# Two-layer cross-attention: ctx's high part split by ScalarE, GpSimd's low parts reordered

### Which function is being tuned?

```python
# layer 0, per sample; conv is a 1x1 convolution over the 256 channels
g, phi = conv(g_w, ctx), conv(phi_w, ctx)          # 128 x 512 each
theta = conv(theta_w, x)
y = (theta.T @ phi / 512) @ g.T                    # computed as theta.T @ (phi @ g.T)
x1 = batchnorm(conv(w_w, y.T)) + x
# layer 1, per sample: 16 heads of 32
a = layernorm(ctx) * gamma + beta
Q, K, V = x1 @ Wq.T, a @ Wk.T, a @ Wv.T
o = softmax(Q @ K.T * 32**-0.5 + mask) @ V
out = x1 + tanh(gate) * (o @ Wo.T)
```

### What was edited?

In the turns with all three samples, ctx's high part goes from GpSimd to ScalarE, behind `exp_sums(5)`, and GpSimd takes ctx's low part ahead of x's low part. VectorE makes `maximum(0)` and `maximum(1)` ahead of its two copies of Q, and `phi_g_out` one maximum earlier. TensorE runs `scores(0)` ahead of the last `attend`. In the first turn VectorE makes both parts of ctx, GpSimd takes four copies of K from ScalarE, ten V products go between the first scores, and ScalarE's table load and its split of `wo` come later. In the last turn twelve output products go behind scores 13 and 14.

```diff
@@ GpSimd
-            def c_high(s):
-                after(pool, c_in, s, 16)
-                after(pool, V_full, s, 0)
-                pool.tensor_tensor(cs[:, 0, :], cin[:, :, :].rearrange("p k n -> p (k n)"),
-                                   zero[:, :].to_broadcast([P, KC * N]), ALU.add).then_inc(cH_done[0], 1)
...
-                    elif half == 1:
+                    elif half == 1 and cb is not None:
                         after(pool, k_moved[0], nb, 4)
...
                     cut_low(2)
+                    for j in range(4):
+                        k_move(1, j)
+                    after(pool, k_moved[1], nb, 4)
                     make_rstd(pb)
+                    x_high(pb)
+                    x_low(pb)
                     cut_low(3)
...
+                if pb is not None and cb is not None:
+                    x_high(pb)
+                    c_low(pb)
+                    x_low(pb)
                 if pb is not None:
-                    x_high(pb)
-                    x_low(pb)
-                    c_high(pb)
-                    c_low(pb)
                     phi_g_parts(pb)
@@ ScalarE
+            def c_high(s):
+                after(act, c_in, s, 16)
+                after(act, V_full, s, 0)
+                act.activation(cs[:, 0, :], cin[:, :, :].rearrange("p k n -> p (k n)"), ACT.Copy).then_inc(cH_done[0], 1)
...
-            act.preload_act_table_set("natural_log_exp_and_others")
             first_normalise()
...
                         cut_high(2)
+                        act.preload_act_table_set("natural_log_exp_and_others")
...
                     q_high(1)
-                    if not attends:
-                        for j in range(4):
-                            k_move(1, j)
                     for j in range(2 if attends else 4):
                         q_move(1, j)
...
-                    if not attends:
-                        cut_high(3)
-                        values(0)
-                        values(1)
                     for n in range(8):
                         exp_sums(n)
-                        if attends and n == 3:
+                        if n == 3:
                             values(0)
+                        if attends and pb is not None and n == 5:
+                            c_high(pb)
+                        if not attends and n == 4:
+                            cut_high(3)
                     log_sums(0)
-                    if attends:
-                        values(1)
+                    values(1)
@@ VectorE
+            def c_high(s):
+                after(dve, V_full, s, 0)
+                dve.tensor_copy(cs[:, 0, :], cin[:, :, :].rearrange("p k n -> p (k n)")).then_inc(cH_done[0], 1)
+
+            def c_low(s):
+                after(dve, cH_done, s, 1)
+                dve.tensor_tensor(cs[:, 1, :], cin[:, :, :].rearrange("p k n -> p (k n)"),
+                                  cs[:, 0, :].bitcast(F32), ALU.subtract).then_inc(cL_done[0], 1)
...
                     q_low(1)
+                if pb is not None and not attends:
+                    stats(pb)
+                    normalise(pb)
+                if projects:
+                    maximum(0)
+                    maximum(1)
                     if attends:
                         q_move(1, 2)
                         q_move(1, 3)
-                if pb is not None and not attends:
-                    stats(pb)
-                    normalise(pb)
-                if projects:
-                    maximum(0)
-                    maximum(1)
                 if attends:
                     out_low(1)
                 if projects:
-                    for n in range(2, 9):
+                    for n in range(2, 7):
                         maximum(n)
+                if pb is not None and not attends:
+                    c_high(pb)
+                if projects:
+                    maximum(7)
+                if pb is not None and not attends:
+                    c_low(pb)
+                if projects:
+                    maximum(8)
...
                     shifts(nb, 0)
+                if pb is not None:
+                    phi_g_out(pb, 0)
+                if projects:
                     maximum(11)
                 if pb is not None:
-                    phi_g_out(pb, 0)
+                    phi_g_out(pb, 1)
                 if projects:
                     maximum(12)
                     shift_rows(nb, 0)
-                if pb is not None:
-                    phi_g_out(pb, 1)
-                if projects:
                     maximum(13)
@@ TensorE
                         attend(ATTEND_AT.index(k))
+                    if not projects and k in (13, 14):
+                        o_matmuls(12 * (k - 13), 12 * (k - 13) + 6)
...
-                    v_matmuls(0, 4 if attends else 24)
-                if attends and projects:
-                    attend(G - 1)
+                    v_matmuls(0, 4 if attends else 14)
...
                     scores(n)
+                    if attends and n == 0:
+                        attend(G - 1)
                     if attends and n < 5:
                         v_matmuls(4 * n + 4, 4 * n + 8)
+                    if not attends and n < 5:
+                        v_matmuls(2 * n + 14, 2 * n + 16)
...
-                    for half in range(2):
-                        for i in range(KC):
-                            o_matmuls(12 * i + 6 * half, 12 * i + 6 * half + 6)
+                    for i in range(KC):
+                        o_matmuls(12 * i + 6, 12 * i + 12)
```

More of the change, by code:

```diff
@@ L932, in turn @@
                     q_low(1)
-                    if attends:
-                        q_move(1, 2)
-                        q_move(1, 3)
                 if pb is not None and not attends:
@@ L941, in turn @@
                     maximum(1)
+                    if attends:
+                        q_move(1, 2)
+                        q_move(1, 3)
                 if attends:
@@ L956, in turn @@
                     shifts(nb, 0)
-                    maximum(11)
                 if pb is not None:
@@ L960, in turn @@
                 if projects:
-                    maximum(12)
-                    shift_rows(nb, 0)
+                    maximum(11)
                 if pb is not None:
@@ L965, in turn @@
                 if projects:
+                    maximum(12)
+                    shift_rows(nb, 0)
                     maximum(13)
```

### What does the profiler show before the change?

The page is one execution under the profiler, slowest core; times in us unless marked ns, Lnnn a source line. Parts: engine busy times, 40 slices in busy tenths (PEclk is TensorE's granted clock), DMA queues, the critical chain, the costliest instruction groups (busy, mean ns, idle before and its releaser), DMA issues.

```text
span 800.0 us, 17363 instructions
## 1 busy us (share of the span) xinstructions
PE 750.5 (94%) x5482; PEld 644.2 (81%) x5482; DVE 527.3 (66%) x1007; ACT 591.6 (74%) x1661; POOL 365.4 (46%) x270
## 2 busy tenths in 40 slices
PE   7958999999999999999999999999999999999987
PEld 7947888788888878888787888878888887888875
DVE  6656675686767667575776767668566766857371
ACT  6775786867768676776768778676777768678793
POOL 1463562745346264543736356264543736355310
PEclk9968999999999999999999999999999999999998
DMA  7530423224131331513224141332413233141220
GB/s 246 134 80 29 106 64 93 61 68 118 54 99 34 111 74 58 128 53 80 53 80 105 54 106 35 109 69 64 122 54 83 50 94 91 54 118 41 59 77 28
DMA packets 33686, 64.72 MB, mean 81 GB/s; under 512 B 7410, under 2 KB 9090, under 8 KB 31618
## 3 DMA queue, kind: packets, MB, share of 16 engines
q1 hardware_dynamic: 33666, 64.46, 29.7%
HBM read 21.90 MB, written 8.40 MB: 38 GB/s over the span
## 4 chain that ended last, share of the span: by engine, by line
PE 73%; POOL 10%; issue 7%; ACT 6%; DVE 3%; DMA 1%; ACTq 0%; DVEq 0%; SPq 0%; POOLq 0%
PE D L997 22%; PE C L997 20%; PE ST L1160 7%; PE PV L1185 6%; PE E L997 6%; POOL gp L407 5%; PE ST L1122 3%; PE D L1122 3%; POOL gp L403 3%; PE PV L1053 3%; PE C L1004 2%; ACT pt L537 2%; DVE pg L729 1%; ACT xs L568 1%; ACT D L549 1%
## 5 line engine op out<-in xcount | busy, mean ns | idle before, releaser
L429 POOL TENSOR_TENSOR kst<-ks,zero 32x512 fp32r<-32x512 f32 x120 | 124.7, 1039 | 167.8 <-PE ST L1160 156.1
L537 ACT ACTIVATE pt<-ST 128x512 f32<-128x512 f32 x248 | 139.6, 598 | 76.9 <-PE ST L1160 73.5
L549 ACT ACTIVATE ST<-ST,nmx 128x256 f32<-128x256 f32 x256 | 114.7, 454 | 35.9 <-DVE nmx L887 35.9
L549 ACT ACTIVATE D<-D,nmx 128x256 f32<-128x256 f32 x256 | 115.9, 465 | 20.5 <-DVE nmx L887 20.5
L887 DVE TENSOR_REDUCE nmx<-D 128x2 f32<-128x512 f32 x128 | 86.2, 684 | 46.5 <-PE D L1122 46.5
L887 DVE TENSOR_REDUCE nmx<-ST 128x2 f32<-128x512 f32 x128 | 86.5, 685 | 29.5 <-PE ST L1122 29.2
L997 PE MATMUL C<-wv,cs 128*128 128x512 f32 x384 | 104.0, 395 | 0.0
L1160 PE MATMUL ST<-qst,kst 99*128 99x256 f32 x496 | 101.1, 298 | 3.0 <-issue 1.5
L997 PE MATMUL D<-xs,wq 128*128 128x256 f32 x768 | 101.4, 282 | 0.0
L997 PE MATMUL D<-cs,wk 128*128 128x256 f32 x768 | 100.2, 281 | 0.0
L997 PE MATMUL E<-wo,os_ 128*128 128x512 f32 x360 | 99.2, 397 | 0.4 <-DVE res L898 0.4
(11 more groups left out here) (135 smaller groups left out, 1369.9 us busy)
## 6 DMA issues: line engine op xcount, KB each, us to landing
cin<-ctx SPq DMA_DIRECT2D x16, 512.0 KB, 3.5
xin<-x SPq DMA_DIRECT2D x16, 512.0 KB, 3.7
kst<-ks SPq DMA_DIRECT2D x128, 64.0 KB
kst<-kst SPq DMA_DIRECT2D x32, 256.0 KB
qst<-gp SPq DMA_DIRECT2D x128, 64.0 KB
qst<-qst SPq DMA_DIRECT2D x32, 256.0 KB
out<-res SPq DMA_DIRECT2D x15, 512.0 KB, 3.0
pt<-wkT SPq DMA_DIRECT2D x1, 1024.0 KB, 7.1
```

The lines of the kernel that those rows point to most:

```text
L429: pool.tensor_tensor(kst[0:DH, n:n + 2, :], ks[DH * j:DH * j + DH, 0, 2 * half:2 * half + 2, :].bitcast(F32), zero[DH * j:DH * j + DH, :]. ...
L537: act.activation(pt[:, k % 8, :], TB[k % len(TB)][:, :], ACT.Exp).then_inc(exp_done[0], 1)
L549: last = act.activation(half_bank, half_bank, ACT.Exp, bias=nmx[:, t, n:n + 1], accum_out=esum[:, t, n:n + 1])
```

### How long did it take before?

| | before |
|---|---|
| median of 3 runs | 802.52 us |
| profiled execution, own time | 801.81 us |
| its span | 800.0 us |
| granted TensorE clock, mean | 0.963 of full speed |
| TensorE busy | 750.5 us (94%) |
| ScalarE busy | 591.6 us (74%) |
| VectorE busy | 527.3 us (66%) |
| GpSimd busy | 365.4 us (46%) |

### Did it help?

Change in run time: +3.2%.

| | before | after |
|---|---|---|
| median | 802.72 us | 829.09 us (822.41 to 833.97, 4 runs) |
| ratio | 1 | 1.0324 (1.0244 to 1.0404) |
| profiled execution, own time | 801.81 us | 831.65 us |
| its span | 800.0 us | 829.6 us |
| granted TensorE clock, mean | 0.963 | 0.963 |

A forecast was written before the change was run, and what follows sets the result against it. TensorE, busy in 94% of the span, was taken to bound the kernel. From 802.5 us, 20 us for later ctx splits in 14 turns less 7 us at first and last turn gave 815.5, predicted as 815 us, range 785 to 829.

The forecast's parts named there:

- The chain of the argument: Loop turn: second scores delay copies, third maximum, row sums, ScalarE's copy, GpSimd's low part and phi_g; +20 us over 14 turns.
- its first link: VectorE's second maximum waits for the second scores, ending at 430.12; the two copies and out's low part follow.
- the size of the delay: Per loop turn: third maximum 1.2 us later, GpSimd's low part of ctx ending 1.4 us later, +20 us over 14 turns.
- the two copies: VectorE's copies of Q, behind the second maximum and ahead of the third, priced at 2.07 us.
- the forecast start: VectorE's copies of Q were to begin at about 430.8, behind second scores ending at 430.12.
- The first and last turn: Shorter waits in the first turn and twelve o products among the last scores: 7 us gained together.
- The way to the other side: Copies under 2.07 us or row sums running ahead split ctx in time: about 773 us; chance of faster 0.27.

### Why the prediction had the direction right and the size too small

The prediction was 815 us, slower, with a range of 785 to 829; the kernel took 829.09 us, at the upper edge. That it lies just at the edge is luck: the four runs go from 822.41 to 833.97 us, with a mean TensorE clock of 0.977 and 0.957, and the prediction had no term for the clock.

**The cause.** The change puts VectorE's two copies of Q behind the first two maxima, and so the third maximum and all later row sums start 2.15 us later in a turn; and it puts ctx's high part on ScalarE behind six of these sums, so that GpSimd's low part and phi_g inherit the delay. phi_g starts 2.48 us later, and at the full clock a turn takes 48.65 us in place of 46.52, 14 times. Each part costs by itself, and together they cost more than their sum. With VectorE's order put back alone the kernel took 783.9 us; with ctx's high part put back on GpSimd alone, 783.4 us; with both put back, 767.0 us. Counted from 767.0, each part alone costs 16 to 17 us and the two together 62 us. The turns at full clock are 46.75, 46.67, 45.53 and, with both parts, 48.65 us: in 14 turns that is 16 to 17 us for each part and 44 us for the two. The other 18 us of the 62 are TensorE's clock, which falls to about half behind phi_g in 10 of the 14 turns of the changed kernel and in no loop turn of the other three.

**The chain of the argument** (second scores, then two copies and the low part of out, then the third maximum, then the sums, ScalarE's copy, GpSimd's low part, phi_g) is what the trace shows step by step, but for its first link: the end of the copies is set by GpSimd and not by the second scores.

**The step that failed is the size of the delay.** The prediction had the third maximum 1.2 us late and phi_g 1.4 us late, for 20 us in 14 turns. Measured: 2.15 and 2.48 us, and 2.13 us a turn at full clock after the 0.3 us or so that the turn gets back behind phi_g, so 14 x 2.13 = 30 us. The term that was too small is the two copies. They were priced at the 2.07 us that they took before, counted from the second scores, where these stood before. In the changed kernel the second copy starts beside GpSimd's x high part and ends 0.28 us after it, wherever it began (its row, from the changed kernel's timeline; x high ends at 439.82).

```profile
438.01 2.09 DVE L879 CAST qst<-gp 32x512 fp32r<-32x512 f32 x1
```

The pair took 2.54 us, and it began 0.47 us later than forecast, because the second scores come 4.01 us behind the last transposed scores of the turn, before 3.54. That second delay is no cause of its own: with TensorE's last attend put back ahead of the first scores, the second scores stood at 3.54 us again, the copies took 3.01 us, and the third maximum started at 8.35 us behind the same mark, as in the changed kernel. So the copies' price from the forecast start is 3.01 us, 0.94 more than 2.07, and 1.2 + 0.94 is 2.14 us. With x's high part moved away the pair took 0.86 us and the kernel 813.1 us. The Trainium skill ("SBUF — State Buffer", section "SBUF: two separate sides") states that VectorE and GpSimd share a pair of ports under an exclusive lock: a GpSimd instruction, or a VectorE instruction of certain kinds, holds it from start to end, and the other blocks. The trace agrees for the copies, with 0.42 us for a copy almost alone and 2.09 us beside an instruction of 1.89. VectorE's low part of out was not held: in the kernel before it took 0.69 us beside the same GpSimd instruction, as it did with GpSimd idle.

**The first and last turn** were put at 7 us of gain. The attention of the first sample starts at 58.80 us in place of 66.93, 8.1 us earlier, and the last turn is 0.3 us shorter: right.

**The way to the other side** that was named, copies faster than 2.07 us or row sums that run ahead, did not come: behind the maxima the copies were slower, and ScalarE waited 2.87 us for the third maximum.

**What the sum left out is TensorE's clock.** In the measured change it is the smaller part: the falls cost about 14 us in the loop turns before (9 of 1.6 us) and 19 after (10 of 1.5 to 2.6). 802.5 + 30 - 8 + 5 is 829 us. It moved the experiments much: of the 45 us that VectorE's old order brings, 14 x 1.9 = 27 us is turn length at full clock, and the other 18 us is falls that no longer come. With TensorE's last attend put back ahead of the first scores, the turn up to phi_g was as long as in the changed kernel and the time 844.6 us, because the clock fell in every turn. Why a turn keeps the clock where its neighbour loses it, with waits of the same length, stays open.

### What carries over to other kernels?

When work is moved ahead of a queue of copies, ask what the copies delay in turn: the first maximum came 2.1 us earlier, but the copies behind the first two held fourteen more maxima by 2.15 us. Price a moved VectorE copy by what GpSimd does at its new place, not by its old row. And before an engine gets work put into a chain of sums that others wait for, check what the chain's delay will do to it: made by ScalarE and not by GpSimd, ctx's high part cost 17 us with the sums in time (783.9 against 767.0 us, VectorE's copies ahead of the maxima) and 46 us with the sums late (829.1 against 783.4). Compare turns as well as times: in the kernel before, the same move (with ctx's low part ahead of x's on GpSimd) left the time as it was (801.7 against 802.4 us), though a turn at full clock grew by 0.35 us, because the clock fell in fewer turns.

### What did the runs show of the hardware?

A VectorE copy of 32x512 float32 from SBUF to SBUF took 0.42 us with GpSimd almost idle, 1.0 us on average beside GpSimd's copies of 1.03 us, and 2.09 us beside one of 1.89 us. The block was one-sided here: GpSimd's x high part, which was running first, took 1.89 us in either case.

In the changed kernel TensorE's granted clock fell to 1.2 GHz in loop turns with no single wait longer than 1.3 us ahead of the fall. Waits of 1.3 and 1.1 us, close together, stood ahead of the fall in 10 of the 14 turns, and ahead of the full clock in the other 4. With VectorE's order put back the second of these waits was as long (1.06 us) and the first at most 0.4 us, and the full clock followed in every one of the 14 turns.
